# A state-space scan on one core: power blocks built 32 columns wide and spread to 64 by ScalarE

## The diff under test

For steps 4 to 23 of each scan, GpSimd makes only two copies of the 16 columns, masked by `par` (8 groups x 32 columns, 128x256 elements), and VectorE transposes these 128x256 elements. ScalarE then writes the 64-column blocks with two ACTIVATEs of 128x256 elements, SBUF to SBUF, each multiplied with one column of `par2` (a per-partition scale of 0 or 1) as a pointer operand. The pair for step i+2 stands in ScalarE's queue behind the copy of step i. `bdt_r` is now raised by ScalarE, and the new semaphore `bdc_r` by VectorE. The scan has three pairs of PSUM banks instead of two, so that step i waits for the add of step i−3. The last level (steps 20 to 23) multiplies 32 columns instead of 80 and squares nothing; its copies on ScalarE go, and its adds wait for TensorE. `ESTEPS` = `HSTEPS` − 4 takes account of the copies that are gone.

```diff
+ESTEPS = HSTEPS - OCT
...
+        BDcs = C0[:, 0:2048].rearrange("p (r s g m) -> p r s g m", r=BDR, s=2, g=8)
...
+        par2 = sb("par2", [P, 2])
...
+        def scan_ps(i):
+            b = (0, 2, 6)[i % 3]
+            return PS[:, b:b + 2, :].rearrange("p b (s w) -> p (b s) w", w=128)
...
@@ power_blocks (GpSimd)
+                if n >= STEPS + OCT:
+                    src = PV[:, 8 * (n % OCT):8 * (n % OCT) + 8, PW:PW + NS].unsqueeze(2).to_broadcast([P, 8, 2, NS])
+                    msk = par[:, :].unsqueeze(1).unsqueeze(3).to_broadcast([P, 8, 2, NS])
+                    gp.tensor_tensor(BDcs[:, step % BDR, 0, :, :].rearrange("p g (a m) -> p g a m", m=NS), src, msk,
+                                     ALU.mult).then_inc(S["bdp_r"], 1)
+                    return
...
@@ the scan's loop on ScalarE
-                    r = n % 2
-                    act.wait_ge(S["lvl_mm"], n + 1)
-                    act.activation(PV[:, 8 * o:8 * o + 8, PW:PW + NS], pv_ps(r)[:, :, NC:NC + NS], ACT.Copy).then_inc(S["lvl_ev"], 1)
+                    if i < SSTEPS - OCT:
+                        act.wait_ge(S["lvl_mm"], n + 1)
+                        act.activation(PV[:, 8 * o:8 * o + 8, PW:PW + NS], scan_ps(i)[:, :, NC:NC + NS], ACT.Copy).then_inc(S["lvl_ev"], 1)
+                    if OCT <= i + 2 < SSTEPS:
+                        m = n + 2
+                        act.wait_ge(S["lvl_mm"], m - BDR + 1)
+                        act.wait_ge(S["bdc_r"], half * (SSTEPS - OCT) + i + 2 - OCT + 1)
+                        for b in range(2):
+                            ins = act.activation(BDTs[:, m % BDR, :, 32 * b:32 * b + 32], BDcs[:, m % BDR, 1, :, :], ACT.Copy, scale=par2[:, b:b + 1])
+                        ins.then_inc(S["bdt_r"], 1)
...
@@ VectorE, before the first stage
+            dve.tensor_tensor(par2[:, :], par4[:, 0::2], par4[:, 1::2], ALU.add).then_inc(S["par_r"], 1)
...
@@ power_mats (VectorE)
+                if n >= STEPS + OCT:
+                    dve.transpose(BDcs[:, step % BDR, 1, :, :], BDcs[:, step % BDR, 0, :, :]).then_inc(S["bdc_r"], 1)
+                    return
...
@@ the scan's loop on TensorE
-                    if i >= 2:
-                        pe.wait_ge(S["scan_h"], half * SSTEPS + i - 1)
+                    if i >= 3:
+                        pe.wait_ge(S["scan_h"], half * SSTEPS + i - 2)
+                    w = NS + NC if i < SSTEPS - OCT else NC // 2
...
-                            mm = pe.matmul(pv_ps(n % 2)[e:e + BW, j, 0:NS + NC], BDTs[e:e + BW, n % BDR, j, :],
-                                           PV[e:e + BW, g, H0:PW + NS], start=True, stop=True)
+                            mm = pe.matmul(scan_ps(i)[e:e + BW, j, 0:w], BDTs[e:e + BW, n % BDR, j, :],
+                                           PV[e:e + BW, g, H0:H0 + w], start=True, stop=True)
...
@@ scan_add (VectorE)
-    dve.wait_ge(S["lvl_ev"], n + 1)
+    if i < SSTEPS - OCT:
+        dve.wait_ge(S["lvl_ev"], half * ESTEPS + STEPS + i + 1)
+    else:
+        dve.wait_ge(S["lvl_mm"], n + 1)
```

More of the change, by code:

```diff
@@ L233, in adaln_ssm_kernel @@
                      "ksa_r", "ktt_mm", "ktt_ev", "yb_mm", "yb_ev", "sums_r", "sb_r", "ua_r",
-                     "bdp_r", "bdt_r", "lvl_mm", "lvl_ev", "scan_h", "cm_r", "kz_r", "tz_r", "tc_r", "k_mm", "ld_k0", "mix_r", "mix_mm", "kt_r", "k_saved",
+                     "bdp_r", "bdt_r", "lvl_mm", "lvl_ev", "scan_h", "bdc_r", "cm_r", "kz_r", "tz_r", "tc_r", "k_mm", "ld_k0", "mix_r", "mix_mm", "kt_r", "k_saved",
                      "ut_mm", "ut_ev", "u_mm", "u_ev", "bdh_r", "o_mm", "t_mm", "y_ev", "bz_r",
@@ L333, in _ @@
                         if g == 8:
-                            sp.wait_ge(S["lvl_ev"], HSTEPS)
+                            sp.wait_ge(S["lvl_ev"], ESTEPS)
                             sp.wait_ge(S["bdp_r"], HSTEPS)
@@ L401, in power_blocks @@
                 else:
-                    gp.wait_ge(S["lvl_ev"], step - OCT + 1)
+                    gp.wait_ge(S["lvl_ev"], half * ESTEPS + n - OCT + 1)
                 if step >= BDR:
@@ L543, in _ @@
             act.wait_ge(S["bct_ev"], 1)
+            act.wait_ge(S["par_r"], 7)
             def even_inputs(half, q):
@@ L586, in late_weights @@
                 if g == 1:
+                    act.wait_ge(S["bdt_r"], HALVES * HSTEPS)
                     act.dma_start(b1row, bo_in.partition_broadcast(P)).then_inc(S["ld_b"], 16)
@@ L875, in column_sums @@
             def column_sums(half, o):
-                dve.wait_ge(S["lvl_ev"], half * HSTEPS + STEPS - OCT + o + 1)
+                dve.wait_ge(S["lvl_ev"], half * ESTEPS + STEPS - OCT + o + 1)
                 sums = SB[:, half * HG + 8 * o:half * HG + 8 * o + 8]
@@ L950, in _ @@
                     if i >= 1:
-                        scan_add(dve, S, PV, pv_ps, half, base, i - 1, ALU)
-                scan_add(dve, S, PV, pv_ps, half, base, SSTEPS - 1, ALU)
+                        scan_add(dve, S, PV, scan_ps, half, base, i - 1, ALU)
+                scan_add(dve, S, PV, scan_ps, half, base, SSTEPS - 1, ALU)
                 for g in range(HG):
@@ L1165, in _ @@
                     pe.wait_ge(S["bdt_r"], base + n + 1)
-                    if base + n >= 2:
-                        pe.wait_ge(S["lvl_ev"], base + n - 1)
+                    if n >= 2:
+                        pe.wait_ge(S["lvl_ev"], half * ESTEPS + n - 1)
                     nw = LW // 2 if half and n < 5 * OCT else LW
@@ L1177, in _ @@
                     mm.then_inc(S["lvl_mm"], 1)
-                pe.wait_ge(S["lvl_ev"], base + STEPS)
+                pe.wait_ge(S["lvl_ev"], half * ESTEPS + STEPS)
                 pe.wait_ge(S["cm_r"], 4 * (half + 1))
@@ L1436, in _, with scan_add @@
                 out2(u, True)
-def scan_add(dve, S, PV, pv_ps, half, base, i, ALU):
+def scan_add(dve, S, PV, scan_ps, half, base, i, ALU):
     k, o, n = i // OCT, i % OCT, base + STEPS + i
     w = 2 ** k
-    dve.wait_ge(S["lvl_ev"], n + 1)
+    if i < SSTEPS - OCT:
+        dve.wait_ge(S["lvl_ev"], half * ESTEPS + STEPS + i + 1)
+    else:
+        dve.wait_ge(S["lvl_mm"], n + 1)
     st = PV[:, 8 * o:8 * o + 8, H0 + w:H0 + NC]
-    dve.tensor_tensor(st, st, pv_ps(n % 2)[:, :, 0:NC - w], ALU.add).then_inc(S["scan_h"], 1)
+    dve.tensor_tensor(st, st, scan_ps(i)[:, :, 0:NC - w], ALU.add).then_inc(S["scan_h"], 1)
 _INS = ['L0_attn_x', 'L0_attn_A', 'L0_attn_Bm', 'L0_attn_Cm', 'L0_attn_Dm', 'L0_attn_ln_w', 'L0_attn_ln_b',
```

## The computation

```python
def step(h, x_t):                                   # state h: 512 channels x 16, one step per token
    h = jnp.einsum('dnm,bdm->bdn', A, h) + Bm[None] * x_t[..., None]
    y_t = jnp.einsum('dn,bdn->bd', Cm, h) + Dm * x_t
    return (h, y_t)
...
h = _layernorm(x) * (1 + ca) + sa                   # x is 1 x 8192 x 512
x = x + ga * attn(h)                                # scan, layer norm, gelu, y @ W_out.T + b_out
h = _layernorm(x) * (1 + cb) + sb
x = x + gb * ffn(h)                                 # 512 -> 64, 16 relus per unit, -> 512
```

## Baseline

| | |
|---|---|
| median of 3 runs | 761.77 us (761.5 to 762.27) |
| span of the profiled execution | 763.1 us; no other time is listed for it |
| TensorE busy | 706.2 us, 93% |
| scan, first half | 123.01 to 158.27 us |
| scan, second half | 282.12 to 317.35 us |
| last stage | about 375 us to the end |

### One profiled run, no edit

The page is one execution under the profiler, slowest core; times in us unless marked ns, Lnnn a source line. Parts: engine busy times, 40 slices in busy tenths (PEclk is TensorE's granted clock), DMA queues, the critical chain, the costliest instruction groups (busy, mean ns, idle before and its releaser), DMA issues.

```text
span 763.1 us, 24715 instructions
## 1 busy us (share of the span) xinstructions
PE 706.2 (93%) x10079; PEld 493.9 (65%) x10079; DVE 533.1 (70%) x1192; ACT 470.9 (62%) x1007; POOL 483.1 (63%) x684
## 2 busy tenths in 40 slices
PE   5797978899999898999699999999999999999997
PEld 4774867888899877887545555555455555555564
DVE  7886866844643468544734688788888888877776
ACT  1674966133322471244246888888988888888872
POOL 5664633743455507654288988788888888887710
PEclk9999999999999999999889999999999999999999
DMA  7977400259500002388423002322232232231114
GB/s 223 364 229 274 154 17 3 44 122 174 127 6 4 3 24 45 86 200 177 143 92 111 1 30 82 111 105 81 92 111 83 85 110 84 84 111 55 57 41 153
DMA packets 78209, 78.18 MB, mean 102 GB/s; under 512 B 16144, under 2 KB 49552, under 8 KB 78096
## 3 DMA queue, kind: packets, MB, share of 16 engines
q1 hardware_dynamic: 77072, 74.76, 32.6%
q10 hardware_dynamic: 1024, 1.84, 0.9%
HBM read 59.28 MB, written 17.30 MB: 100 GB/s over the span
## 4 chain that ended last, share of the span: by engine, by line
PE 49%; DVE 1%; POOL 0%; ACT 0%; DVEq 0%; issue 0%; ACTq 0%; POOLq 0%
PE PS L1309 30%; PE PS L1378 4%; PE PS L1356 4%; PE PS L1301 4%; PE PS L1343 4%; PE PS L1393 1%; PE PS L1319 1%; PE PS L1330 0%; ACT arenaC L664 0%; DVE ebs L979 0%; PE PS L1323 0%; DVE arenaC L995 0%; DVEq L86 0%; POOL sy L392 0%; DVE XY L833 0%
## 5 line engine op out<-in xcount | busy, mean ns | idle before, releaser
L1309 PE MATMUL PS<-arenaC,arenaA 128*128 128x512 f32 x512 | 242.0, 605 | 0.0
L408 POOL TENSOR_TENSOR arenaC<-arenaA,par 128x512 f32<-128x512 f32 x104 | 107.3, 1039 | 82.6 <-ACT arenaA L647 41.8
L1309 PEld LDWEIGHTS PS<-arenaC,arenaA 128*128 128x128 f32 x512 | 90.2, 191 | 87.6 <-issue 83.1
L1172 PE MATMUL PS<-arenaA,arenaC 64*64 64x80 f32 (+1 forms) x1792 | 116.4, 233 | 9.0 <-DVE arenaC L821 4.0
L700 ACT ACTIVATE arenaA<-PS,ffc 128x256 f32<-128x256 f32 x224 | 111.8, 578 | 12.3 <-PE PS L1356 12.3
L1175 PE MATMUL PS<-arenaA,arenaC 64*64 64x64 f32 (+1 forms) x1792 | 114.7, 218 | 2.3 <-issue 2.3
L1025 DVE SCALAR_TENSOR_TENSOR PS<-arenaA,ffc,PS 128x256 f32<-128x256 f32 x196 | 95.2, 486 | 22.3 <-ACT arenaA L700 5.7
L1172 PEld LDWEIGHTS PS<-arenaA,arenaC 64*64 64x64 f32 x1792 | 96.0, 138 | 15.6 <-issue 7.9
L821 DVE STREAM_TRANSPOSE arenaC<-arenaC 128x512 f32<-128x512 f32 x104 | 73.0, 705 | 43.1 <-POOL arenaC L408 35.9
L1175 PEld LDWEIGHTS PS<-arenaA,arenaC 64*64 64x64 f32 x1792 | 98.5, 137 | 2.8 <-issue 2.8
L672 ACT ACTIVATE arenaA<-PS,lnwb 128x256 f32<-128x256 f32 x128 | 65.8, 574 | 44.3 <-PE PS L1301 44.3
(11 more groups left out here) (198 smaller groups left out, 1252.3 us busy)
## 6 DMA issues: line engine op xcount, KB each, us to landing
arenaC<-kernel_taps SPq DMA_DIRECT2D x64, 256.0 KB, 4.7
XY<-in_L_attn_x SPq DMA_DIRECT2D x38, 256.0 KB, 5.6
arenaC<-in_L_attn_x SPq DMA_DIRECT2D x15, 512.0 KB, 3.6
out<-arenaC SPq DMA_DIRECT2D x15, 512.0 KB, 2.7
arenaC<-in_L_attn_x SPq DMA_DIRECT2D x26, 256.0 KB, 4.7
XY<-in_L_wmod SPq DMA_DIRECT2D x6, 1024.0 KB, 9.2
XY<-in_L_attn_x SPq DMA_DIRECT2D x11, 512.0 KB, 3.5
out<-XY SPq DMA_DIRECT2D x10, 512.0 KB, 2.8
```

The source lines that it names most:

```text
L408: gp.tensor_tensor(BDs[:, step % BDR, :, :].rearrange("p g (a m) -> p g a m", m=NS), src, msk, ALU.mult).then_inc(S["bdp_r"], 1)
L1172: pe.matmul(pv_ps(r)[e:e + BW, j, LW - nw:LW + NS], BDTs[e:e + BW, b, j, :], PV[e:e + BW, g, PW - nw:PW + NS], start=True, stop=True)
L1309: mm = pe.matmul(PS[:, 2 + t, :], zT[:, u % 2, q, t * P:(t + 1) * P], WoT[:, q, :], start=False, stop=(q == QB - 1))
```

## Timing with the edit

The changed kernel takes 752.11 us (median of 4 runs, 750.68 to 752.96), the kernel before 762.02 in the same set (4 runs, 761.5 to 764.11). A later set of 6 runs gave 753.01, ratio 0.9887 (0.9859 to 0.9914).

The account below looks back on a forecast made before the run. TensorE, 93% busy, was taken as the bound, held in the scans by a three-step loop. 763.1 − 8.0 (two scans at 4.0) + 0.1 gave 755.2 us profiled, 753.9 as the median; range 751.3 to 758.3.

Parts of the forecast that it names:

- the stages add up: Whole kernel: TensorE's stages don't overlap, so time taken out of a scan is taken out of the kernel.
- the old three-step loop: Scan before: copy, block, transpose, add and TensorE's step make a loop of 4.28 us for three steps.
- the costs of block, transpose, pair and last level: Scan: block 0.58 us, transpose 0.43, ScalarE's pair 0.90, last level 0.93 a step.
- the loop over ScalarE as the new bound: Scan after: TensorE and ScalarE's copy and pair hand over to each other, 2.57 us for two steps, 1.28 a step.
- the memset of block 12: GpSimd's 1.45 us memset behind block 12 stretches the scan now; afterwards 1.4 us of slack covers all but 0.1.
- the 0.5 us that BDH take back: End of scan: output products wait for GpSimd's fourth BDH, so the convolution starts at 33.4 us, not 32.9.
- taps that move with the stage: Output stage: tap loads from the sixth on follow TensorE's freed buffers; the fourth and fifth stay over 2 us ahead.
- Rival C: Output stage not ready earlier, waiting for taps gives the gain back; time up to 761.8 us; chance 0.04.
- TensorE's own pace: Scan: TensorE alone needs 1.25 us a step, read from 96 matmuls taking 3.81 us for three steps.
- rival A: ScalarE's pair at a bound: 0.70 us gives 751.7 (chance 0.05), 1.10 gives 758.2 (0.12 together with B).
- It no longer sets the pace: Scan: with the third pair and narrow blocks the old loop takes 3.6 us for four steps, 0.9 a step.
- Rival B: Half-width costs nearly full width on GpSimd and VectorE; a scan gains 2.9 us, time 756; 0.12 with A's high end.

Follow-up runs that it names:

- before_repeat: The kernel before, unchanged, run once more for a second profile; its profiled execution takes 759.1 us.
- changed_repeat: The changed kernel, unchanged, run and profiled once more; 753.01 us (6 runs), ratio 0.9887.
- banks3_only: The kernel before with only the third pair of PSUM banks and its shifted wait; blocks stay 512 wide, no ScalarE pair, last level 80 columns; 752.0 us, ratio 0.9877.
- the best variant: Changed kernel with 512-wide blocks, without ScalarE's pair, and with the fourth Tring memset behind the first four BDH; 753.01 us (8 runs), ratio 0.99.

## Afterwards

### Why the prediction was right, and where it was not

**The size** was 8.0 − 0.1 us; the undisturbed scans give 2 x (37.18 − 32.51) = 9.3, the medians 9.9 and, in the later set, 761.64 − 753.01 = 8.6. All agree within the spread of the runs. The second profiles say the same by stages: before_repeat is 8.0 us longer than changed_repeat (759.1 − 751.1), the two scans up to the first convolution are 9.35 us longer, and everything else together is 1.3 us shorter. Of the 1.3 us that the forecast falls short of 9.3, the pace explains 16 x (1.28 − 1.245) = 0.6 a scan.

**Right:** the stages add up; the old three-step loop; the costs of block, transpose, pair and last level (adds 0.93 apart, as forecast); the loop over ScalarE as the new bound; the memset of block 12 hidden in the changed kernel; the 0.5 us that BDH take back (2.43 − 1.93); taps that move with the stage. Rival C expected the gain to be given back there; from first to last convolution the output stages take 48.8 and 54.2 us before (48.8 and 52.2 in before_repeat) and 50.3 and 51.2 after (48.9 and 51.1 in changed_repeat), so it isn't.

**The term that was mis-sized is TensorE's own pace.** I divided 3.81 us of the earlier trace rows by three steps and got 1.27, "about 1.25 from start to start". That stretch also holds the end of the last matmul, and its steps don't follow each other undisturbed: ScalarE's copies in it start 1.18 and 1.31 us apart (130.57, 131.75, 133.06). Undisturbed, a step is 1.11 us (banks3_only). So "TensorE alone needs 1.25" was wrong by 0.14. With 1.25 the loop over ScalarE seemed to cost next to nothing, 1.28 against 1.25 a step; in truth it holds TensorE at 1.245 where 1.11 was to be had, 0.27 us in each two steps. That the pace would be set by TensorE and ScalarE handing over to each other was right, and the forecast 2.57 for the round came near the measured 2.49 because in that loop TensorE's step does take long: 1.37 from weight load to copy, against 1.25 + 0.09; copy and pair 1.07 against 1.10; the handover to TensorE 0.05 against 0.13. That the same 1.25 nearly fits a step begun after a wait, for which it hadn't been read, is luck. It also makes the low end of rival A no floor: with "TensorE's own 1.25" a scan gains 5.1 us, and banks3_only's second scan gains 5.5.

**The second fault is one of attribution.** "It no longer sets the pace" was worked out for the third pair with narrow blocks, and never for the third pair alone, where the loop is 4.28 us for four steps, 1.07 a step. That sum was to be had from the same rows. It would have shown that the narrow blocks have nothing to gain behind three pairs, and, with TensorE's pace read rightly, that the pair on ScalarE brings a bound of 1.245 where 1.11 to 1.18 were to be had.

**Rival B** expected a smaller gain if half-width costs full width. It doesn't: 0.61 and 0.44 us against 1.04 and 0.71. Full width without the pair, which is another kernel than B's, gives a larger gain (28.83 against 30.08).

**Open:** the kernels with wide blocks and three pairs take 0.8 to 1.1 us longer in the first scan than in the second. In the first scan of all four profiles TensorE stands for 0.61 or 0.88 us behind the same matmul (the 121st after the memset's gap); the profile puts that to TensorE's issue and names no releaser. Whether VectorE's add ahead of its transpose in the queue, with two pairs, would have opened the loop as well wasn't tried. And whether the some 2 us between the changed kernel and the best variant exist in the kernel's time isn't settled by 6 to 8 runs.

### What to carry to other kernels

When several edits open the same loop, price each alone before the sum: here one more pair of banks and one shifted wait gave all of the gain, and the costlier rearrangement beside it, which would have given most of it alone, took some of it back inside the scans. Take an engine's own pace from a stretch in which its consumers start evenly and never late, not from busy time that may hold short waits. Work moved onto an idle engine isn't free if that engine stands in the loop between two steps: there each 0.1 us of it cost 0.1 us in every two steps.

### What the runs showed of the hardware

TensorE's granted clock falls from 1.00 to 0.50, the lower of its two levels (2.4 and 1.2 GHz), for some 4 us at a time and sometimes for 7 to 10, mostly at places that differ from run to run. One place comes back in every profile of before and of the changed kernel: TensorE waits 7.3 us ahead of the last stage (in before from 373.5 to 380.77), and the clock is 0.50 from 376 to 386 there. The windows of the changed kernel's first profile, around the end of the second scan (busy of TensorE, weight loads, VectorE, ScalarE, GpSimd; granted clock; DMA share and GB/s):

```profile
300.00:306.00 6.00, 5.64 (x174) 5.26 (x168) 3.75 (x9) 5.57 (x14) 2.98 (x7) 1.00 0.07 23
306.00:310.00 4.00, 3.78 (x20) 2.52 (x22) 0.17 (x1) 0.00 (x0) 2.25 (x5) 0.57 0.83 228
310.00:315.00 5.00, 5.00 (x140) 4.76 (x140) 3.03 (x8) 1.60 (x3) 2.86 (x4) 1.00 0.43 99
```

and TensorE's timeline there:

```profile
306.22 3.71 PE L1305 MATMUL PS<-arenaC,arenaA 64*128 64x256 f32 x16 [0.52 <-DVE arenaA L1475]
309.86 3.97 PE L1310 MATMUL PS<-XY,arenaC 128*64 128x64 f32 x128
```

The clock of 0.57 is the mean of a window that isn't all at one level; from 306 on it is 0.62, 0.50, 0.50 and 0.68 us by us. The same 16 matmuls that take 2.00 us elsewhere take 3.71. Before it TensorE had been busy with the scan, with no wait longer than 0.60 us. The same kernel's second profile has no such stretch at this place. That is why single scans in the table stand in brackets, and one reason why kernels whose scans differ by 1 us can't be ordered by their times.
